# A transformer layer on eight cores: three means earlier, the second tile's projection and first norm ahead of the token loop, and the last tile's down product in other PSUM banks

### What is the reference?

```python
# per batch element: x is [2048, 1024]; _layernorm has no gain of its own
x = x + _layernorm(attn(_layernorm(x)))
x = x + _layernorm(ffn(_layernorm(x)))

def attn(x):                       # 16 heads of 64
    q, k, v = split(x @ W_w.T + W_b)
    w = softmax(causal(q @ k.T / sqrt(1024)) + bias[rel_idx])
    y = x + (w @ v) @ proj_w.T + proj_b
    return layernorm(y) * ln_g + ln_b

def ffn(x):                        # inner size 4096
    return bit(silu(bit(x, w_gate)) * bit(x, w_up), w_down)

def bit(x, w):                     # rows of x to 8 bit integers, w to -1, 0, 1
    scale = 1 / max(mean(abs(w)), 1e-5)
    wq = clip(round(w * scale), -1, 1) / scale
    s = 127 / max(max(abs(x), axis=-1), 1e-5)
    return (clip(round(x * s), -128, 127) / s) @ wq.T
```

### What was edited?

The three means are taken by TensorE and ScalarE at groups 60, 116 and 170 instead of 112, 165 and 218. The projection of the second tile moves from the token loop to group 310 of the attention stage (`SECOND_PROJ`), and the addition of it, the statistics and the first norm move ahead of the token loop on VectorE; the input norm and the bias of that tile go from ScalarE and GpSimd to VectorE. The last tile's down product accumulates in `ps_last`, which lies in the banks of `ps_u`, so it waits for the last product of gate and up and not for the read of `ps_dn`. SyncE issues every tile's third transpose ahead of the store of the tile before, and for the last tile the fourth transpose and four weight loads too. Its output is scaled and has its residual added (on VectorE, not GpSimd) and is stored in two halves of 512 columns. The declaration of a new semaphore, `v_fin`, is left out below.

```diff
 SLOT, BEFORE, TURN = block_slots()
-MEAN_AT = (112, 165, 218)
+MEAN_AT = (60, 116, 170)
 FIRST_PROJ = PER_PAIR * (NP - 1) + 6
 FIRST_CHAIN = 186
 UP_AT = PER_PAIR * (NP - 1) + 6
+SECOND_PROJ = PER_PAIR * (NP - 1) + 30
...
             ps_u = [psum(m, f"ps_u{i}", [128, 512]) for i in range(2)]
             ps_dn = psum(m, "ps_dn", [128, D])
             ps_pj = [psum(m, f"ps_pj{i}", [128, 512]) for i in range(2)]
+        with ExitStack() as m:
+
+            ps_gu = psum(m, "ps_gu", [128, D])
+            ps_last = psum(m, "ps_last", [128, D])
 
         NSMALL = len(SMALL)
...
             for t in range(1, NT + 1):
                 transpose_gu(t - 1, 0)
                 transpose_gu(t - 1, 1)
+                transpose_gu(t - 1, 2)
+                if t == NT:
+                    transpose_gu(t - 1, 3)
+                    for i in range(4):
+                        load_down(8 * (t - 1) + i + 4)
+                    store_out(t - 2)
+                    break
                 if t >= 2:
                     store_out(t - 2)
-                transpose_gu(t - 1, 2)
                 for i in range(8):
                     if 8 * (t - 1) + i + 4 < 8 * NT:
                         load_down(8 * (t - 1) + i + 4)
...
                         load_x(t + 2)
                     if i == 5 and t + 1 < NT:
                         transpose_xq(t + 1)
-            store_out(NT - 1)
-            E.wait_ge(s_out, 16 * NT)
+            for h in range(2):
+                E.wait_ge(v_fin, h + 1)
+                E.dma_start(out=out[(NT - 1) * 128:NT * 128, h * 512:(h + 1) * 512], in_=ob[:, h * 512:(h + 1) * 512]
+                            ).then_inc(s_out, 16)
+            E.wait_ge(s_out, 16 * (NT + 1))
 
 
         def gpsimd_program(E):
...
             def add_bias(t):
                 if t < NT:
-                    E.wait_ge(a_xpb, t)
+                    E.wait_ge(a_xpb, t - 1)
                     E.tensor_tensor(yb[:], yb[:], pb_bc[:], OP.add).then_inc(p_xpb, 1)
 
-            add_bias(1)
             for t in range(NT + 2):
                 if t >= 2:
                     rstd_out(t - 2)
+                if 2 <= t <= NT:
                     add_residual(t - 2)
                 if t + 1 < NT:
                     rstd(t + 1, mv1, rs1, v_mv1, p_rs1)
...
                         E.wait_ge(a_sm, NSMALL)
                         project(0, 0)
                         project(0, 1)
+                    if gg - LAG == SECOND_PROJ:
+                        project(1, 0)
+                        project(1, 1)
 
 
             def gate_up(t, k):
...
                 pi = 8 * t + i
                 E.wait_ge(l_wd[pi % 4], 16 * (pi // 4 + 1))
                 E.wait_ge(l_gt[i // 2], 16 * (t + 1))
-                if i == 0 and t:
+                to = ps_last if t == NT - 1 else ps_dn
+                if i == 0 and t == NT - 1:
+                    E.wait_ge(a_silu, 8 * NT)
+                    E.wait_ge(v_prod, 8 * NT)
+                elif i == 0 and t:
                     E.wait_ge(a_o, t)
                 for kc in range(4 * i, 4 * i + 4):
                     for fh in range(2):
-                        mm = E.matmul(ps_dn[:, fh * 512:(fh + 1) * 512], gq_fm[:, kc, :],
+                        mm = E.matmul(to[:, fh * 512:(fh + 1) * 512], gq_fm[:, kc, :],
                                       wd_sb[:, pi % 4, kc - 4 * i, fh * 512:(fh + 1) * 512],
                                       start=(kc == 0), stop=(kc == 31))
                 mm.then_inc(t_wd, 1)
...
                 for k in range(8):
                     if t < NT:
                         gate_up(t, k)
-                    if k < 2 and t + 1 < NT:
-                        if t == 0 and k == 0:
+                    if k < 2 and t >= 1 and t + 1 < NT:
+                        if t == 1 and k == 0:
                             E.wait_ge(p_o, 4 * NP)
                         project(t + 1, k)
                     if t == 1 and k == 1:
...
                 keep_values(t)
 
 
+            def norm_of_x(t):
+                own.inc(E.tensor_scalar(yb[:], xr[:], rsx[:, t:t + 1], nbx[:, t:t + 1], OP.mult, OP.add))
+                own.wait(E)
+                own.inc(E.tensor_tensor(yb[:], yb[:], pb_bc[:], OP.add))
+                own.wait(E)
+
             def add_proj(t, fh):
                 cols = slice(fh * 512, (fh + 1) * 512)
                 E.wait_ge(t_pj, 2 * t + fh + 1)
-                if t and fh == 0:
-                    E.wait_ge(p_xpb, t)
+                if t >= 2 and fh == 0:
+                    E.wait_ge(p_xpb, t - 1)
                 E.tensor_tensor(yb[:, cols], ps_pj[fh][:], yb[:, cols], OP.add).then_inc(v_y, 1)
 
             def row_stats(of, mv, done):
...
                 E.wait_ge(t_wd, 8 * t + 8)
                 if t:
                     E.wait_ge(p_rso, t)
-                row_stats(ps_dn, mvo, v_mvo)
+                row_stats(ps_last if t == NT - 1 else ps_dn, mvo, v_mvo)
 
 
             for u in range(U_EARLY, FIRST_CHAIN):
                 weight_unit(u)
             E.wait_ge(l_first, 16)
             E.wait_ge(l_bc, 48)
-            own.inc(E.tensor_scalar(yb[:], xr[:], rsx[:, 0:1], nbx[:, 0:1], OP.mult, OP.add))
-            own.wait(E)
-            own.inc(E.tensor_tensor(yb[:], yb[:], pb_bc[:], OP.add))
-            own.wait(E)
+            norm_of_x(0)
             add_proj(0, 0)
             add_proj(0, 1)
             stats_y(0)
...
             for u in range(FIRST_CHAIN + 3, NU):
                 weight_unit(u)
 
+            E.wait_ge(v_xq, 1)
+            E.wait_ge(l_xr, 16)
+            norm_of_x(1)
+            add_proj(1, 0)
+            add_proj(1, 1)
+            stats_y(1)
+            norm_y(1)
+
             for t in range(NT + 2):
                 nxt = t + 1 < NT
                 if t < NT:
                     product(t, 0)
                 if t >= 2:
                     stats_out(t - 2)
-                if nxt:
+                if t == NT + 1:
+                    for h in range(2):
+                        cols = slice(h * 512, (h + 1) * 512)
+                        E.wait_ge(a_o, NT + h)
+                        E.tensor_tensor(ob[:, cols], ob[:, cols], x1(NT - 1)[:, cols], OP.add).then_inc(v_fin, 1)
+                later = t >= 1 and nxt
+                if later:
                     add_proj(t + 1, 0)
                 if t < NT:
                     product(t, 1)
...
                     round_gu(t - 1, 2)
                 if t < NT:
                     product(t, 2)
-                if nxt:
+                if later:
                     add_proj(t + 1, 1)
                     stats_y(t + 1)
                 if 1 <= t <= NT:
...
                 if t < NT:
                     product(t, 3)
                     largest(t, 1)
-                if nxt:
+                if later:
                     norm_y(t + 1)
                 if t < NT:
                     product(t, 4)
...
                 E.wait_ge(p_rso, t + 1)
                 if t:
                     E.wait_ge(s_out, 16 * t)
+                if t == NT - 1:
+                    for h in range(2):
+                        cols = slice(h * 512, (h + 1) * 512)
+                        E.activation(ob[:, cols], ps_last[:, cols], AF.Identity, bias=bo[:], scale=rso[:]).then_inc(a_o, 1)
+                    return
                 E.activation(ob[:], ps_dn[:], AF.Identity, bias=bo[:], scale=rso[:]).then_inc(a_o, 1)
 
-            norm_of_x(1)
             E.wait_ge(p_o, 4 * NP)
             for t in range(NT + 2):
                 if t < NT:
```

More of the change, by code:

```diff
@@ L206, in build @@
                                                   sem("a_gi"), sem("v_gq"))
-        v_mvo, p_rso, a_o, p_fin, s_out = sem("v_mvo"), sem("p_rso"), sem("a_o"), sem("p_fin"), sem("s_out")
+        v_mvo, p_rso, a_o, p_fin, v_fin, s_out = (sem("v_mvo"), sem("p_rso"), sem("a_o"), sem("p_fin"), sem("v_fin"),
+                                                  sem("s_out"))
         place, offset = {}, {}
```

### Where does the old version spend its time?

How to read it: one execution, slowest core, us unless ns; L and a number is a source line. 1 busy time by engine, 2 the same in 40 slices (tenths; PEclk the granted TensorE clock), 3 DMA queues, 4 the chain that set the end, 5 groups by cost and what they waited for, 6 DMA issues and landing times.

```text
span 1340.5 us, 24016 instructions; the slowest of 8 cores (1325.1 to 1340.5 us)
## 1 busy us (share of the span) xinstructions
PE 1219.7 (91%) x7997; PEld 499.2 (37%) x8070; DVE 800.1 (60%) x1118; ACT 606.7 (45%) x779; POOL 248.9 (19%) x388
## 2 busy tenths in 40 slices
PE   1777899999999999867999999999999999999974
PEld 0333333333333333222444444444444444444431
DVE  3563576619876676665665666566656665666530
ACT  1352688788888887813133223322333133313320
POOL 4221011102112012111022122212221222122102
PEclk9999999999999999978999999999999999999998
DMA  9899999928788898731555655564556555645554
GB/s 197 221 299 227 261 323 302 286 96 226 181 232 239 224 249 255 268 122 40 132 128 147 168 145 131 138 177 139 137 139 175 132 144 135 180 128 145 127 151 110
DMA packets 202823, 243.13 MB, mean 181 GB/s; under 512 B 92480, under 2 KB 166336, under 8 KB 202704
## 3 DMA queue, kind: packets, MB, share of 16 engines
q1 hardware_dynamic: 196128, 222.41, 59.9%
q0 software_dynamic: 5520, 14.99, 6.2%
q10 hardware_dynamic: 1056, 4.19, 1.0%
HBM read 212.38 MB, written 16.91 MB: 171 GB/s over the span
## 4 chain that ended last, share of the span: by engine, by line
PE 63%; DMA 17%; DVE 10%; issue 6%; ACT 3%; POOL 2%; DVEq 0%; POOLq 0%; ACTq 0%; SPq 0%
PE ps_dn L690 16%; PE ps_g L675 16%; PE ps_u L678 16%; DMA chunk<-wgT 5%; DMA chunk<-wdT 4%; DMA chunk<-wuT 4%; PE ps_pj L646 4%; DVE stage L782 3%; PE ps_sm L578 3%; DMA x_sb<-x 3%; DVE wg_sb L782 3%; PE ps_s L611 2%; PE ps_o L634 2%; PE ps_s L616 1%; PE ps_den L637 1%
## 5 line engine op out<-in xcount | busy, mean ns | idle before, releaser
L1026 ACT ACTIVATE p_sb<-ps_s 128x1024 bf16<-128x1024 f32 (+1 forms) x320 | 279.9, 901 | 45.8 <-PE ps_s L616 36.7
L675 PE MATMUL ps_g<-wg_sb,xq_fm 128*128 128x512 fp8e4 x1024 | 245.3, 383 | 22.1 <-DMA xq_fm<-xq_tm 20.4
L690 PE MATMUL ps_dn<-wd_sb,gq_fm 128*128 128x512 fp8e4 x1024 | 237.7, 381 | 15.3 <-ACT ob L1086 12.0
L678 PE MATMUL ps_u<-wu_sb,xq_fm 128*128 128x512 fp8e4 x1024 | 243.2, 381 | 0.0
L1074 ACT ACTIVATE g_act<-ps_g,rsg 128x512 bf16<-128x512 f32 x128 | 86.8, 682 | 295.8 <-PE ps_u L678 294.6
L873 DVE TENSOR_TENSOR gu<-g_act,ps_u 128x512 f32<-128x512 bf16 x128 | 87.4, 683 | 215.8 <-ACT g_act L1074 215.8
L675 PEld LDWEIGHTS ps_g<-wg_sb,xq_fm 128*128 128x128 bf16 x1024 | 100.5, 98 | 145.5 <-issue 28.3
L690 PEld LDWEIGHTS ps_dn<-wd_sb,gq_fm 128*128 128x128 bf16 x1024 | 100.1, 98 | 138.4 <-issue 20.0
L678 PEld LDWEIGHTS ps_u<-wu_sb,xq_fm 128*128 128x128 bf16 x1024 | 100.7, 98 | 122.4 <-issue 2.8
L611 PE MATMUL ps_s<-oT,k_sb 64*64 64x512 bf16 (+3 forms) x1280 | 121.0, 367 | 5.0 <-ACT p_sb L1026 2.0
L634 PE MATMUL ps_o<-p_sb,v_sb 128*64 128x512 bf16 (+3 forms) x640 | 119.8, 371 | 3.8 <-ACT osb L1033 3.8
(11 more groups left out here) (114 smaller groups left out, 1193.7 us busy)
## 6 DMA issues: line engine op xcount, KB each, us to landing
wd_sb<-wd_q SPq DMA_DIRECT2D x128, 512.0 KB, 4.3
chunk<-wgT SPq DMA_DIRECT2D x49, 512.0 KB, 8.5
chunk<-wdT SPq DMA_DIRECT2D x44, 512.0 KB, 6.2
chunk<-wuT SPq DMA_DIRECT2D x42, 512.0 KB, 6.8
chunk_more<-wuT SPq DMA_DIRECT2D x22, 512.0 KB, 19.8
chunk_more<-wdT SPq DMA_DIRECT2D x20, 512.0 KB, 18.8
x_sb<-x SPq DMA_DIRECT2D x16, 512.0 KB, 10.5
out<-ob SPq DMA_DIRECT2D x16, 512.0 KB, 3.0
```

Source lines behind the costliest of these rows:

```text
L675: E.matmul(ps_g[k % 2][:], xq_fm[:, t % 2, kc, :], wg_sb[:, kc, k * 512:(k + 1) * 512], start=(kc == 0), stop=(kc == 7))
L678: mm = E.matmul(ps_u[k % 2][:], xq_fm[:, t % 2, kc, :], wu_sb[:, kc, k * 512:(k + 1) * 512], start=(kc == 0), stop=(kc == 7))
L690: mm = E.matmul(ps_dn[:, fh * 512:(fh + 1) * 512], gq_fm[:, kc, :], wd_sb[:, pi % 4, kc - 4 * i, fh * 512:(fh + 1) * 512], start=(kc == 0) ...
L1026: E.activation(p_sb[:, gg % 3, :, 0:n], ps_s[gg % 2][:, :, 0:n], AF.Exp, scale=1.0).then_inc(a_exp, 1)
```

### How long did it take before?

| | before |
|---|---|
| time, median of 3 runs | 1343.06 us (1335.67 to 1344.76) |
| the profiled execution | 1342.18 us, span 1340.5 us |
| spans of the eight cores | 1325.1 to 1340.5 us |
| TensorE matmul busy | 1219.7 us, 91% of the span |
| VectorE, ScalarE busy | 800.1 us (60%), 606.7 us (45%) |
| TensorE busy, 520 to 568 us (end of attention) | 43.15 of 48 us |
| TensorE busy, 568 to 581 us | 0.35 of 13 us, granted clock 0.63 |
| TensorE busy, 581 to 624 us (first tile's gate and up) | 33.44 of 43 us, granted clock 0.90 |
| TensorE busy, 624 to 1299 us (the token loop) | 672.33 of 675 us, granted clock 1.00 |
| TensorE busy, 1299 to 1340.5 us (last down product, end) | 15.80 of 41.5 us, granted clock 0.78 |

### What did the forecast say?

TensorE was taken to pace the token loop, its steady work unchanged, so time came from gaps at both ends: 14 + 6.5, about 20 us, giving 1322 us, range 1310 to 1334 us.

### What happened to the run time?

Change in run time: -1.4%.

The changed kernel takes 1321.82 us (median of 4 runs, 1319.48 to 1323.17), the kernel before beside it 1339.68 us (4 runs, 1335.67 to 1344.76): ratio 0.9863, 95% interval 0.9819 to 0.9907, 17.9 us less. Some executions of one and the same kernel run slow, with a lower granted clock on a whole die; the times and ratios here leave them out. The spans of the eight cores are 1307.7 to 1317.9 us, where they were 1325.1 to 1340.5 us.

What follows compares the result with a forecast made beforehand.

Steps and rivals of the forecast that it cites:

- The total: Whole kernel: 14 us gained at the token loop's start plus 6.5 at its end, about 20 us, giving 1322 us.
- The means: VectorE before the second pass: taking the first mean at group 60 returns 20 us or more of 27.1 us standstill.
- What paced the first tile after that: Token loop's start: the first tile's projection and GpSimd pace its chain, ready near 566 us; TensorE's 12.93 us wait goes.
- The second tile: Token loop's start: first product held about 3 us, second wait near 7 us, start near 610 instead of 623.94 us.
- The rival: Second pass loses 27.1 us to loads, tile 2's norm delays first products some 10 us: about 1347 us; slower by over 1%: 0.03.
- The end: Last down product: other banks about 4 us, with loads and transposes ahead of the store about 5; half-size outputs 1 to 2.

### Why was the prediction right, and which of its terms were off?

**The main cause.** The kernel is faster because TensorE lost two gaps, one at each end of the token loop, and each comes from a part of the change by itself. With the three means at groups 60, 116 and 170 alone, the time from the end of attention to the second tile's first gate matmul fell from 49.5 us (mean of eight cores; 55.6 on core 4, the slowest) to 41.0 us on every core, and the time to 0.9935 of before. Of these 8.5 us 6.7 are TensorE's wait for the first tile's integers, and most of the rest are the matmuls right behind it: the first eight of gate took 2.80 to 3.57 us, now 1.89. With the new end alone, the stretch behind the last up matmul fell from 45.0 to 37.2 us, and the time to 0.9962. Both together gave 0.9868, from two executions (the product of the two is 0.9897, inside the interval of 0.9805 to 0.9930), and the whole change 0.9863. The third part, the second tile's projection and first norm ahead of the loop, gave nothing that shows: 0.9998 alone (0.9973 to 1.0022), and with early means 41.0 us at the start with it and without it, counting the 3.55 us by which it lengthens attention.

**The total** was forecast at 1322 us and measured at 1321.8. Part of that is luck. The forecast took about 20 us off 1343.06 us; a fourth run of the kernel before brought its median to 1339.68, and the gain was 17.9. The sum was read from the slowest core of one execution, whose span fell by 22.8 us; the mean over the cores fell by 18.4 us.

**The means** were said to give back 20 us or more of a 27.1 us standstill of VectorE, not all, since the blocks that had been loaded during it would run out. Here the step failed in size and in its reason. On core 4 VectorE reached the first tile's work 49.7 us earlier (501.4 for 551.1): 9.3 us because the first pass ended sooner in that execution, 27.1 us from the standstill, and 13.2 us because its waits for the down matrix fell from 27.6 to 14.4 us (smaller terms cancel). The second pass didn't lose the 27.1 us again; it got ahead of the loads of the up matrix and of the constants, issued at 522 to 527 us, into which its last blocks had fallen. (Blocks of the down matrix issued from 515 to 560 us took 9.7 us to land before, 5.2 us after. The traces bear this out; no run tried it by itself.)

**What paced the first tile after that** was said to be its projection and GpSimd, with the integers ready near 566 us. On core 4 VectorE's work on that tile, once begun, waited 1.6 us in all for GpSimd and not for the projection. What it waited for was the load of the norm's constants (three of 512 KB): 34.3 us there, 23.5 to 36.0 us over the eight cores. That load had paced the first tile before the change too, on five of eight cores, with waits of 1.9 to 12.9 us; the prediction read core 4, one of the three where VectorE itself came late. What the earlier means changed for the five is how long the load took. Core 3 in the kernel before, and then with the means alone moved (VectorE's first instruction for the tile; the load of the last constant, with us to landing at the end):

```profile
540.59 0.81 DVE L914 TENSOR_SCALAR yb<-xr,rsx,nbx 128x1024 f32<-128x1024 f32 x1 [12.92 <-DMA b_bc<-lnb_row]
b_bc<-lnb_row POOLq DMA_DIRECT2D x1, 512.0 KB, 17.9
```

```profile
526.87 0.81 DVE L914 TENSOR_SCALAR yb<-xr,rsx,nbx 128x1024 f32<-128x1024 f32 x1 [42.01 <-DMA b_bc<-lnb_row]
b_bc<-lnb_row POOLq DMA_DIRECT2D x1, 512.0 KB, 8.6
```

Over the eight cores the last constant landed 14.6 to 22.9 us after its issue before, while four to six blocks of the down matrix were under way, and 7.7 to 10.9 us after it with the means alone moved, with no such block under way. That the blocks are what slowed it is read from the traces; no run held them back by themselves. With the constants there at 535.7 us on core 4, the integers were written by 561.8 us and transposed by 565.0, and attention ended at 571.2; what VectorE gained beyond bought no time. It does serve as slack. With the means at their old groups one execution had a core on which TensorE stood 23.1 us and another with 0.5 us, and the slowest core sets the time; in the profiled executions of the three kernels with early means no core waited, and the transposed integers landed 2.5 to 7.1 us ahead of attention's end.

**The second tile** was forecast to cost about 3 us at the first product, to keep a wait near 7 us, and to start near 610 us. Measured on core 4: 2.21 us, 6.00 us, 609.34 us. The reason given for the first, that the second tile's norm must wait for GpSimd, was 1.5 us of the norm's 11.2 us; otherwise VectorE began it late, behind its last ternary units. From attention to the second tile, 55.6 us became 38.1 + 3.55, the 14 us of the forecast. The whole of it belongs to the means, which alone bring 41.0 us; the prediction didn't separate the two.

**The rival**, the way to a slower kernel, was that the second pass would lose the 27.1 us again to its loads and that the second tile's norm would only hold up the first products. The first half did not happen. The second half is what that part does by itself: with the second tile's projection and norm moved and the means left, TensorE waited 2.35 to 7.90 us for the first product, and the time was the same as before. The 1347 us named for it were not built up from terms.

**The end** was forecast at 6.5 us: about 4 for the other banks, 1 for loads and transposes not behind a store, 1 to 2 for output in halves. Over the eight cores it gave 7.8 us: the down product began 10.2 instead of 13.8 us after the last up matmul (3.6), took 17.8 instead of 19.1 us to its statistics (1.3), and from there the span ended after 9.25 instead of 12.15 us (2.9). The halves were worth about twice their term: on core 4 scaling and adding the residual took 2.24 instead of 3.69 us, and most of the rest came behind the store. Some waiting for weights is left (1.62 us on core 4), since the four loads need buffers that the same down product sets free. The three were changed together; the split is read from the traces, and no run shows each alone.

### What carries over to other kernels?

When a long stream on one engine hangs on a tiny result of another (here a 0.17 us read of a mean), look at when its inputs exist and where it stands in the other engine's program: the first sums were there at 140.0 us and the mean was written at 295.4, while the stream had no more to do from 268.6. Such a stream may be far from the critical path for most of the time and still set the end where it feeds the next stage, and its delay can push its loads into those that the next stage needs, so that more than the wait itself comes back. Look for that on every core: here the slowest core showed an engine that came late, and most of the others a load that landed late. Work that is moved ahead of a stage gains only if the engine that must do it gets there in time, and a program on many cores should be judged by its slowest core in each execution, not by a typical one.

### What did the runs show of the hardware?

The same program differs from core to core in when its weight stream is through. In one execution of the kernel with only the new end, the first tile's norm began at 531.9 us on one core and at 557.5 us on another. With early means all eight cores of the profiled executions wait for the constants, and the difference no longer reaches TensorE.

Loads that are in flight together slow each other. The last constant, 512 KB, goes out with two others and just ahead of 4 MB of the up matrix. With four to six 512 KB blocks of the down matrix beside them it landed 14.6 to 22.9 us after its issue (eight cores of the kernel before), and 7.7 to 11.4 us after without a block (eight cores of the changed kernel). The Trainium skill, "DMA: Bandwidth & Descriptors", section "Queues, rings and completion order", says that each DMA engine takes the queues that have work in turn, a packet at a time. The traces agree as far as these numbers go; the turns themselves are not seen in it.

TensorE's clock costs differently for nearly the same wait. In the changed kernel every core waits 2.21 to 2.36 us for the first product; on cores 1, 2 and 5 the next eight matmuls took 1.89 us (2.73 to 3.57 us on the others), and the second tile came 36.4 to 36.5 us after attention, while on the other five it came 38.1 us after. Windows of core 2 and of core 4 around that wait (busy time of each engine with its count, then the granted clock, DMA share and GB/s):

```profile
579.00:583.00 4.00, 2.38 (x12) 1.11 (x13) 3.18 (x5) 0.06 (x1) 0.79 (x2) 1.00 0.95 263
583.00:587.00 4.00, 4.00 (x20) 1.85 (x19) 0.69 (x1) 0.69 (x1) 0.00 (x0) 1.00 0.11 38
```

```profile
579.00:583.00 4.00, 2.23 (x8) 0.96 (x9) 3.34 (x6) 0.34 (x1) 0.79 (x2) 0.83 0.92 257
583.00:587.00 4.00, 4.00 (x16) 1.56 (x15) 0.00 (x0) 0.69 (x1) 0.00 (x0) 0.74 0.33 115
```

Core 2 kept a granted clock of 1.00, the level of 2.4 GHz; core 4 had 0.83 and 0.74 in the two stretches, a part of each at 1.2 GHz, and its next eight matmuls took 2.73 us. So a wait of 2.2 us cost some cores 1.7 us more. After the wait of 6.00 us the first eight took 3.57 us on core 2.
